# Top-64 attention with interleaved feed-forward: pieces placed behind the next group's first scores, and the ranked threshold found on GpSimd

## What was changed

The piece of the feed-forward that TensorE does in a step is issued after the first two heads' scores of the next group, ahead of `across_tail`, instead of after `burst`. `find_rank` leaves VectorE and becomes one chain of linked GpSimd instructions at the head of GpSimd's step; the comparison for equality is a subtraction and a comparison with zero, the reduction over the 16 places is folded in halves (8, 4, 2, and a last sum), and the flag and its sum over the heads are made by separate instructions. The correction for rows with at most 64 keys (before: `spare_few`) closes the same chain, and the semaphore for it is gone.

```diff
--- before.py
+++ after.py
@@ -1104,9 +1104,11 @@
         m16 = sb("m16", [P, 2, GH, DEPTH])
         rank = sb("rank", [P, TPB, DEPTH - 1])
         place = sb("place", [P, GH, DEPTH - 1])
-        picked = sb("picked", [P, 2, GH, DEPTH - 1])
+        picked = sb("picked", [P, 2, GH, DEPTH])
         thr = sb("thr", [P, 2, 2, GH])
         bad = sb("bad", [P, 2, GH + 1])
+        least_next = sb("least_next", [P, GH])
+        two = sb("two", [P, 2])
         flags = sb("flags", [P, 2, GH + 1])
         left = below[:, 0, :]
         m8 = sb("m8", [P, ROUNDS, 8])
@@ -1167,7 +1169,6 @@
         s_gen = sem("gen")
         s_ht = sem("ht")
         s_low = sem("low")
-        s_few = sem("few")
         s_burst = sem("burst")
         s_ob = sem("ob")
         s_top = sem("top")
@@ -1205,9 +1206,6 @@
 
         def few_keys(g):
             return place_of(g)[1] * P + 1 + PRE <= TOPK
-
-        def few_count(g):
-            return sum(few_keys(i) for i in range(g + 1))
 
         def scored(g):
             return min(width(g), SEQ)
@@ -1339,10 +1337,7 @@
                                      start=False, stop=True, skip_group_check=True)
                 if mine(b, k - LAG + 1):
                     g = k - LAG + 1
-                    if few_keys(g):
-                        pe.wait_ge(s_few, few_count(g))
-                    else:
-                        pe.wait_ge(s_rank, g + 1)
+                    pe.wait_ge(s_rank, g + 1)
                     last = pe.matmul(BAD, T.ones[:, 0:1], bad[:, g % 2, :], start=True, stop=True, skip_group_check=True)
                 if mine(b, k - LAG - 1):
                     pe.wait_ge(s_ohT, k - LAG)
@@ -1445,6 +1440,7 @@
                     ahead, late = mine(b, k + 1), mine(b, k - LAG)
                     if ahead:
                         scores(k + 1, (0, 1))
+                    tensor_slot(F, pe, *slot(b, k))
                     if late:
                         across_tail(k - LAG)
                         across(k - LAG, (0, 1))
@@ -1454,7 +1450,6 @@
                         across(k - LAG, (2, 3))
                     if has_burst(b, k):
                         burst(b, k)
-                    tensor_slot(F, pe, *slot(b, k))
                     if late:
                         values(k - LAG, (0, 1))
                         values(k - LAG, (2, 3))
@@ -1625,6 +1620,7 @@
             pool.memset(v[:, :, :, :, :, AD + 1:VW], 0.0).then_inc(s_one, 1)
             pool.memset(v_tail[:, :, :, :, :, :], 0.0).then_inc(s_one, 1)
             pool.memset(k_end[:, :, :, :, :], 0.0).then_inc(s_one, 1)
+            link(pool.memset(picked[:, :, :, :], 0.0))
             pool.wait_ge(s_one, 5)
 
             def first_thresholds(b):
@@ -1689,14 +1685,36 @@
                 pool.tensor_tensor(nl[:, q, :, :], nmax[:, q, :].unsqueeze(2).to_broadcast([P, GH, PRE]),
                                    nh[:, q, :].unsqueeze(2).to_broadcast([P, GH, PRE]), ALU.subtract).then_inc(s_neg, 1)
 
-            def spare_few(g):
+            def find_rank(g):
 
                 t, q = place_of(g)[1], g % 2
-                pool.wait_ge(s_rank, g + 1)
-                pool.tensor_scalar(thr[:, q, 0, :], thr[:, q, 0, :], T.tab[:, t, 2:3], T.tab[:, t, 3:4], ALU.mult,
-                                   ALU.add).then_inc(s_pool, 1)
-                done[0] += 1
-                pool.tensor_scalar(bad[:, q, :], bad[:, q, :], T.tab[:, t, 2:3], None, ALU.mult).then_inc(s_few, 1)
+                shape = [P, GH, DEPTH - 1]
+                pool.wait_ge(s_m16, (g + 1) * GH)
+                pool.wait_ge(s_c2, (g + 1) * GH)
+                link(pool.tensor_tensor(place[:, :, :], rank[:, t, :].unsqueeze(1).to_broadcast(shape),
+                                        c2[:, q, :].unsqueeze(2).to_broadcast(shape), ALU.subtract))
+                link(pool.tensor_scalar(place[:, :, :], place[:, :, :], 0.0, None, ALU.is_equal))
+                for n in range(2):
+                    ins = pool.tensor_tensor(picked[:, n, :, 0:DEPTH - 1], place[:, :, :], m16[:, q, :, n:n + DEPTH - 1], ALU.mult)
+                link(ins)
+                if g >= 2:
+                    pool.wait_ge(s_mb, (g - 1) * GH)
+                    pool.wait_ge(s_flag, g - 1)
+                for span in (8, 4, 2):
+                    link(pool.tensor_tensor(picked[:, :, :, 0:span], picked[:, :, :, 0:span],
+                                            picked[:, :, :, span:2 * span], ALU.add))
+                link(pool.tensor_tensor(thr[:, q, :, :], picked[:, :, :, 0], picked[:, :, :, 1], ALU.add))
+                link(pool.tensor_scalar(least_next[:, :], thr[:, q, 1, :], 0.0, None, ALU.max))
+                link(pool.tensor_tensor(least_next[:, :], least_next[:, :], thr[:, q, 0, :], ALU.subtract))
+                link(pool.tensor_scalar(bad[:, q, 0:GH], least_next[:, :], 0.0, None, ALU.is_ge))
+                link(pool.tensor_tensor(two[:, :], bad[:, q, 0:2], bad[:, q, 2:4], ALU.add))
+                ins = pool.tensor_tensor(bad[:, q, GH:GH + 1], two[:, 0:1], two[:, 1:2], ALU.add)
+                if few_keys(g):
+                    link(ins)
+                    link(pool.tensor_scalar(thr[:, q, 0, :], thr[:, q, 0, :], T.tab[:, t, 2:3], T.tab[:, t, 3:4],
+                                            ALU.mult, ALU.add))
+                    ins = pool.tensor_scalar(bad[:, q, :], bad[:, q, :], T.tab[:, t, 2:3], None, ALU.mult)
+                ins.then_inc(s_rank, 1)
 
             for f in range(FT):
                 F.pool_scale(pool, 0, f)
@@ -1708,6 +1726,8 @@
                     F.pool_rstd(pool, 2)
                 first_thresholds(b)
                 for k in steps(b):
+                    if mine(b, k - 3):
+                        find_rank(k - 3)
                     if mine(b, k - 1):
                         pool.wait_ge(s_c1, k * GH)
                         secant(k - 1)
@@ -1716,8 +1736,6 @@
                         newton(k)
                     if mine(b, k - 3):
                         negate(k - 3)
-                        if few_keys(k - 3):
-                            spare_few(k - 3)
                     gpsimd_slot(F, pool, *slot(b, k))
             F.pool_rstd(pool, 3)
             for f in range(FT):
@@ -1816,31 +1834,6 @@
                         dve.match_replace(z, m16[:, q, u, 0:8], z, SENT).then_inc(s_low, 1)
                     else:
                         dve.max(m16[:, q, u, 8:16], z).then_inc(s_m16, 1)
-
-            def find_rank(g, stage):
-
-
-                t, q = place_of(g)[1], g % 2
-                shape = [P, GH, DEPTH - 1]
-                if stage == 0:
-                    dve.wait_ge(s_m16, (g + 1) * GH)
-                    dve.wait_ge(s_c2, (g + 1) * GH)
-                    ins = dve.tensor_tensor(place[:, :, :], rank[:, t, :].unsqueeze(1).to_broadcast(shape),
-                                            c2[:, q, :].unsqueeze(2).to_broadcast(shape), ALU.is_equal)
-                    signal(ins)
-                dve.wait_ge(s_dve, done[0])
-                if stage == 1:
-                    for n in range(2):
-                        ins = dve.tensor_tensor(picked[:, n, :, :], place[:, :, :], m16[:, q, :, n:n + DEPTH - 1],
-                                                ALU.mult)
-                    signal(ins)
-                elif stage == 2:
-                    if g >= 2:
-                        dve.wait_ge(s_mb, (g - 1) * GH)
-                    signal(dve.tensor_reduce(thr[:, q, :, :], picked[:, :, :, :], AX_X, ALU.add))
-                elif stage == 3:
-                    dve.scalar_tensor_tensor(bad[:, q, 0:GH], thr[:, q, 1, :], 0.0, thr[:, q, 0, :], ALU.max, ALU.is_ge,
-                                             accum_out=bad[:, q, GH:GH + 1]).then_inc(s_rank, 1)
 
             def general(g, u):
 
@@ -1971,8 +1964,6 @@
                     if mine(b, k - LAG):
                         choose(k - LAG)
                     for u in range(GH):
-                        if mine(b, k - 3):
-                            find_rank(k - 3, u)
                         if mine(b, k - LAG):
                             mask(k - LAG, u)
                     if mine(b, k - LAG):
```

## The program it belongs to

```python
x = L0_attn_a_u                                   # [2, 512, 256]
x = x + mamba2(_layernorm(x))                     # state-space mixer, one per token row
x = x + ffn(_layernorm(x))
x = x + topk_attention(_layernorm(x))
x = x + ffn(_layernorm(x))

def topk_attention(x):                            # HEADS=16, HEAD_DIM=16, K=64, P=4 prefix keys
    scores = jnp.einsum('bhqd,bhkd->bhqk', q, k) / HEAD_DIM ** 0.5
    scores = jnp.where(_causal_mask(S, Sk)[None, None], NEG_INF, scores)
    topk_vals, topk_idx = jax.lax.top_k(scores, K)
    masked = jnp.full_like(scores, NEG_INF).at[bi, hi, si, topk_idx].set(topk_vals)
    attn = jax.nn.softmax(masked, axis=-1)
    return jnp.einsum('bhqk,bhkd->bhqd', attn, v).transpose(0, 2, 1, 3).reshape(B, S, LATENT) @ Wo + bo

def ffn(x):                                       # E=8 LoRA experts of rank 16, 2 per token, D=256, F=1024
    w, idx = jax.lax.top_k(jax.nn.softmax(x @ Wr + br), 2)
    combine = jnp.einsum('tk,tke->te', w, jax.nn.one_hot(idx, E))
    a = gelu_new((x @ W1 + b1)[:, None, :] + jnp.einsum('ter,efr->tef', t1, B1) * SCALING)
    ca = a * combine[:, :, None]
    return ca.sum(axis=1) @ W2 + combine.sum(-1, keepdims=True) * b2 + l2
```

## The kernel as it stood

| | |
|---|---|
| time, median of 3 runs | 1079.51 us (1078.28 to 1082.76) |
| profiled execution: time, span | 1077.45 us, 1075.7 us |
| TensorE busy | 816.2 us (76%) |
| VectorE busy | 640.5 us (60%) |
| ScalarE busy | 443.2 us (41%) |
| GpSimd busy | 273.1 us (25%) |
| granted TensorE clock, mean of the span | 0.822 |

### Its profile

One profiled execution on the slowest core, in us unless ns is written; L12 is line 12 of the kernel. 1 busy time (PEld: TensorE's weight loads), 2 busy tenths in 40 slices (PEclk: granted clock), 3 DMA queues, 4 the chain that ended last, 5 costly groups with the idle time before them and its releaser, 6 DMA issues. The chain is left out here.

```text
span 1075.7 us, 14152 instructions
## 1 busy us (share of the span) xinstructions
PE 816.2 (76%) x4292; PEld 495.2 (46%) x4292; DVE 640.5 (60%) x2079; ACT 443.2 (41%) x1210; POOL 273.1 (25%) x752
## 2 busy tenths in 40 slices
PE   1857778599797677578668777876587987977899
PEld 0335435445663243244336654732344544655546
DVE  1636446343313887888888723328878888873333
ACT  0422333032133858446345432248378546543140
POOL 2124023221001633223322400026144333240030
PEclk9969789699898878667668888778668868888899
DMA  8000000000000000000000000000000000000000
GB/s 300 0 1 1 1 1 0 1 0 1 1 3 1 1 2 2 1 1 2 1 2 2 1 2 0 2 1 1 2 1 2 2 2 1 7 12 7 1 0 20
DMA packets 7114, 10.38 MB, mean 10 GB/s; under 512 B 1216, under 2 KB 5952, under 8 KB 7008
## 3 DMA queue, kind: packets, MB, share of 16 engines
q1 hardware_dynamic: 7008, 9.23, 2.5%
HBM read 8.13 MB, written 1.05 MB: 9 GB/s over the span
## 5 line engine op out<-in xcount | busy, mean ns | idle before, releaser
L1543 ACT ACTIVATE a_junk<-a_y,a_thr 128x516 bf16<-128x516 f32 (+3 forms) x384 | 211.0, 552 | 1.1 <-POOL a_thr L1653 1.1
L1771 DVE TENSOR_SCALAR_CACHE_REDUCE a_y<-ps,a_shift 128x260 f32<-128x260 f32 (+3 forms) x128 | 65.4, 548 | 59.9 <-PE ps L1326 50.2
L1557 ACT ACTIVATE a_prT<-ps 128x256 f32<-128x256 f32 (+3 forms) x128 | 53.0, 431 | 115.6 <-PE ps L1387 114.9
L1377 PE MATMUL ps<-a_qT,a_kT 32*128 32x128 f32 x640 | 70.6, 362 | 33.1 <-ACT a_prT L1557 33.1
L1323 PE MATMUL ps<-a_kT,a_qT 32*128 32x260 f32 (+3 forms) x256 | 66.6, 564 | 28.2 <-DVE a_y L1771 26.6
L1360 PE MATMUL ps<-a_qT,a_k_end 128*16 128x128 f32 x64 | 15.0, 324 | 89.6 <-DVE a_mt L1895 86.8
L844 POOL TENSOR_TENSOR f_aT<-f_aT,f_wT 128x512 f32<-128x512 f32 x32 | 42.3, 1330 | 149.0 <-ACT f_aT L831 149.0
L1377 PEld LDWEIGHTS ps<-a_qT,a_kT 32*128 32x128 f32 x640 | 54.9, 244 | 45.8 <-ACT a_prT L1557 39.5
L770 PE MATMUL ps<-f_tm,b1l 128*128 128x512 f32 x128 | 72.5, 680 | 0.0
L1543 ACT ACTIVATION_READ_ACCUMULATOR a_junk<-a_y,a_thr 128x1 f32 x384 | 72.2, 188 | 0.0
L761 PE MATMUL ps<-xnT,w 128*128 128x512 f32 x128 | 69.0, 671 | 0.6 <-ACT f_aT L831 0.6
(11 more groups left out here) (275 smaller groups left out, 1644.2 us busy)
## 6 DMA issues: line engine op xcount, KB each, us to landing
w2a<-in_w2a SPq DMA_DIRECT2D x1, 1536.0 KB, 13.8
w_in<-in_w_in SPq DMA_DIRECT2D x1, 1288.0 KB, 8.8
x<-in_x SPq DMA_DIRECT2D x1, 1024.0 KB, 5.2
w<-in_w SPq DMA_DIRECT2D x1, 1024.0 KB, 11.4
out<-x SPq DMA_DIRECT2D x8, 128.0 KB, 1.7
w_out<-in_w_out SPq DMA_DIRECT2D x1, 512.0 KB, 9.8
b1l<-in_b1l SPq DMA_DIRECT2D x1, 512.0 KB, 12.1
wq<-in_wq SPq DMA_DIRECT2D x1, 512.0 KB, 9.1
```

Of the source, the lines that this page charges most:

```text
L1377: pe.matmul(ps[:, TB[u % 2], j * P:(j + 1) * P], kT[own, half, j * P:(j + 1) * P], qT[own, mq, t * P:(t + 1) * P], start=(j == 0), stop=Fa ...
L1543: act.activation(junk[:, u % 2, 0:width(g)], y[:, g % YR, u, 0:width(g)], ACT.Sign, bias=bias(u), scale=-1.0, accum_out=out[:, g % 2, u:u ...
L1771: dve.tensor_scalar(y[:, g % YR, u, 0:scored(g)], banks(g, u), shift[:, t, h:h + 1], None, ALU.add, ALU.max, accum_out=ymax[:, g % YR, u:u ...
```

## Forecast, written ahead of the run

No engine was taken as the limit alone; VectorE was busiest in the attention loop (83.92 of 100 us), so relieving it was worth most. 19 + 3 + 10 - 8 = 24 us off gave 1055.5 us, range 1032 to 1080 us.

## Timing with the edit

The edit saved 3.7% of the run time.

The changed kernel took 1039.56 us (median of 4 runs, 1036.49 to 1042.05) against 1081.03 us for the kernel before in the same comparison: a ratio of 0.9633 (95% interval 0.9601 to 0.9666), 3.7% faster. The forecast was 1055.5 us with a range of 1032 to 1080 us: right in direction and range, but 24 us off was forecast and some 41 us came off.

A forecast was written before the change was run, and what follows sets the result against it.

The forecast's parts named there:

- the order's term: Attention loop, feed-forward piece moved behind the next group's first scores: 10 us gained by handing over earlier, against 8 us lost.
- the earlier scores: Attention loop: scores and values handed over one piece earlier, a third of twice VectorE's 15.0 us wait, 10 us off.
- the charge: Eight late steps: TensorE reaches the piece while ScalarE is still at the previous Gelu, about 1 us each, 8 us added.
- VectorE's term: Attention loop: ranked-threshold work leaves VectorE, 19 us off, and its wait for the last count ends, 3 us off.
- the work between the masks: VectorE's ranked-threshold steps between its masks, partly hidden by them: 0.6 us in each of 32 groups, 19 us off.
- a wait on ScalarE's count: VectorE no longer waits for the last count before it masks; mostly hidden by reading the flags, 3 us off.
- GpSimd's chain: About 13 small linked operations on GpSimd, some 4 us a group, expected to fit in ahead of the flag matmul.
- The strongest way to the other side: GpSimd's chain delays later thresholds, the Gelu wait holds late masked scores 1 us more: 1090 us; slower by over 0.5%: 0.12.

## Looking back

### Why the prediction was right in direction and too small by 17 us

**Main cause.** The feed-forward piece that TensorE does in each step of the attention loop was put into a gap in which TensorE had been idle. TensorE issued it right after the small flag and head matmuls; the values and the next group's first scores stood behind it, so ScalarE and VectorE waited for TensorE, and after the scores TensorE itself waited for VectorE's masks (4.68 us in the step shown at 499 us). With the piece behind values and scores, all three waits fell: ScalarE's for the heads from 70.8 to 5.5 us, VectorE's for scores from 50.2 to 34.6, TensorE's for the masks from 86.8 to 58.7. The order of TensorE's instructions alone, with the ranked threshold still on VectorE, took the kernel from 1080.4 to 1050.9 us. That is 29.6 us without one instruction more or less.

**Values and scores both have to come first.** With the piece between values and scores, ScalarE's wait was 5.5 us and the kernel took 1064.3 us, no better than 1061.7 us with the piece in its old place (ranked threshold on GpSimd in both). With scores ahead and values behind the piece, ScalarE waited 143.2 us and the kernel took 1103.3 us. Only values and scores both ahead of the piece gave 1039.6 us. A wait of 70.8 us on one engine was no measure of what its removal is worth: with it gone, the two loops of the 1064.3 us kernel took 583.6 us in the profiled execution against 589.6, and those of the changed kernel 556.2.

**The step that failed: the order's term.** I gave the earlier scores 10 us (a third of twice the 15.0 us that VectorE waited for them in the first loop; over the whole span it was 50.2 us) and charged 8 us for TensorE reaching the piece while ScalarE was still at the previous Gelu: 2 us net, against 29.6 us measured alone and 22.2 us on top of the other part. Two things were wrong. I looked at who waits for TensorE, and not at the wait of TensorE for the masks that the piece could fill; that row stood in the same view, 86.8 us in 17 waits over the span, though waits of up to 14.2 us in it belong to the slower general way and stayed. And the charge was not paid: TensorE did wait 21.5 us in all for the Gelu, but with the pieces that hang on a Gelu put back behind `burst` it waited 3.7 us and the kernel took 1043.6 us, no less than 1039.6.

**Where the gain lies.** In the profiled executions the two loops took 604.4 us before and 556.2 after. Of these 48.2 us the 16 late steps hold 36.2 (265.3 us before, 229.0 after); these are eight in each loop, whose pieces are ranks, down projection or none. The rest lies in the steps around them. Outside the loops the changed kernel's execution took 12.8 us more on work that the change leaves alone, so the span shows 35.4.

**The clock goes with it.** In the late steps TensorE's granted clock was 0.76 and 0.80 before and 0.84 and 0.90 after, where 1.0 is the level of 2.4 GHz and 0.5 that of 1.2 GHz; its busy time for nearly the same instructions fell from 210.4 to 188.2 us. With the order alone it was 0.83 and 0.88. The piece now bridges a gap behind which TensorE used to run slower: the two tail matmuls behind it took 0.61 us before and 0.39 us after in the step at 499 us. The Trainium skill ("TensorE: Matmul & The Clock Gate", "What's actually happening") ties the level to how busy the array has been. In the late steps the trace agrees: TensorE's busy share rose from 79 to 82% together with the clock. I had no term for this. The end of the wait and the higher clock come together, and how much of the 29.6 us is the clock and how much is the wait was not separated.

**VectorE's term was about right.** I expected 22 us (19 for the work between the masks, 3 for a wait on ScalarE's count). With only the move to GpSimd the kernel took 1061.7 us, 18.7 us less. In one step of 260-wide masks the stretch up to the start of the tail mask (L1895, L1888) shrank from 1.97 to 1.18 us, 0.79 us against the 0.6 that I counted. It starts with the first rank instruction before and with the first mask after; the first row of each fence is where it starts, the last where it ends. Before:

```profile
407.09 0.22 DVE L1828 TENSOR_TENSOR a_place<-a_rank,a_c 128x60 f32<-128x60 f32 x1 [1.90 <-ACT a_junk L1543]
...
409.06 0.17 DVE L1895 TENSOR_TENSOR a_mt<-a_mb,a_nh 128x16 bf16<-128x16 bf16 x1
```

After:

```profile
404.81 1.15 DVE L1881 TENSOR_SCALAR a_mb<-a_y,a_thr 128x260 bf16<-128x260 f32 x4 [1.17 <-issue]
405.99 0.18 DVE L1888 TENSOR_TENSOR a_mt<-a_mb,a_nh 128x16 bf16<-128x16 bf16 x1
```

The idle time ahead of it went from 1.90 to 1.17 us. But the wait for the count is not what pays: with copies of the five instructions put back on VectorE, and no wait on ScalarE, the late steps took 241.6 us, as with the order alone (240.8). The two parts do not add up in the whole time, 29.6 and 18.7 us alone and about 41 together; in the loops of the profiled executions they do not get in each other's way, 26.9 and 14.8 us alone and 48.2 together. So an overlap of the two inside the loops is not shown.

**GpSimd's chain fitted, as expected.** The chain of small instructions that finds the ranked threshold on GpSimd was forecast at 4 us a group; in the step at 409 us it ran from 408.95 to 413.75 us, 4.8 us, and over the kernel it added 3.8 us busy a group. The strongest way to the other side, that this chain makes the thresholds late, showed only as 4.9 us of waiting on ScalarE in all (1.1 us before).

**The busiest engine was not the first to relieve.** The Trainium skill ("Perfetto Trace Analysis", "Identifying the Most-Contended Engine") says to optimize the engine of highest occupancy first. In the loop that is VectorE (84%), and relieving it gave 18.7 us. The Trainium skill ("Perfetto Trace Analysis", "Optimization Strategy") goes on to ask what blocks in an engine's gaps and how to make that start sooner. VectorE's gaps were waits for scores that stood behind TensorE's piece; moving the piece gave 29.6 us, and the measurement puts it first.

### What to carry to other kernels

Where work that nobody waits for stands on an in-order engine, look for the one wait of that engine in each step, and put the work there, behind everything that other engines wait for. No single wait was its price here: ScalarE's fell to 5.5 us in an order that won nothing, and TensorE's own fell to 40.2 us in the order that took 1103.3 us. So try the orders, and look at the granted clock of the stretch beside the waits. Two reliefs of one loop are measured alone and together, and stretch by stretch as well: stretches that the change does not touch can take back part of the gain, 12.8 us of it in the execution profiled here.

### What the runs showed of the hardware

GpSimd can hold up VectorE. In one step of the changed kernel two instructions of VectorE on 128x260, each a comparison and a multiplication, took 1.97 us while GpSimd's 128x512 product ran; in the kernel before, such a pair took 0.88 us with hardly any GpSimd work beside it. The timelines, after and then before:

```profile
407.31 1.97 DVE L1827 SCALAR_TENSOR_TENSOR a_below<-a_y,a_thr 128x260 f32<-128x260 f32 x2
407.73 1.27 POOL L844 TENSOR_TENSOR f_aT<-f_aT,f_wT 128x512 f32<-128x512 f32 x1 [4.25 <-ACT f_aT L831]
```

```profile
411.66 0.88 DVE L1809 SCALAR_TENSOR_TENSOR a_below<-a_y,a_thr 128x260 f32<-128x260 f32 x2
```

Over the kernel this line's longest instruction went from 756 to 1573 ns, and its busy time from 64.8 to 69.1 us. The Trainium skill ("SBUF — State Buffer", "Who interferes with whom") has GpSimd and VectorE share one pair of ports as an exclusive lock; the trace agrees, since the pair ends 0.28 us after GpSimd's product does. The cost of the whole chain's collisions was not measured by itself.

The granted clock also differed in a stretch that the change does not touch. Between the loops 55.0 us became 62.2, on the same instructions, with the clock at 0.71 instead of 0.86. Before, then after:

```profile
642.00:697.00 55.00, 44.97 (x228) 33.48 (x228) 20.66 (x75) 13.98 (x31) 2.05 (x2) 0.86 0.01 2
626.40:688.60 62.20, 53.76 (x227) 42.33 (x228) 20.72 (x75) 14.09 (x31) 2.06 (x2) 0.71 0.01 2
```

Over the eight kernels this stretch, here from the last transpose of heads to the next loop's first scores' mask, has two lengths. It took 60.7 to 62.2 us at a clock of 0.80 to 0.83 before, with the move to GpSimd alone and with only the late pieces in front, and 67.0 to 68.1 us at 0.70 to 0.72 in the other five. What decides between the two stays open, and with one profiled execution each it is not shown that the change has a part in it. In the same way the start, up to the first scores' mask, took 333.0 us in the changed kernel and 332.7 with only the late pieces in front, and 326.2 to 327.9 us in the other six.
